# State-space stage: convolution folded into the projection, the step projection multiplied out, state sums two steps behind, and TensorE's other work placed in other half steps

**Trace summary.** The page is one execution under the profiler, slowest core; times in us unless marked ns, Lnnn a source line. Parts: engine busy times, 40 slices in busy tenths (PEclk is TensorE's granted clock), DMA queues, the critical chain, the costliest instruction groups (busy, mean ns, idle before and its releaser), DMA issues. The chain is left out here.

```text
span 2688.1 us, 37988 instructions
## 1 busy us (share of the span) xinstructions
PE 2128.1 (79%) x13727; PEld 803.0 (30%) x13727; DVE 1868.3 (70%) x3014; ACT 1491.8 (55%) x2121; POOL 653.8 (24%) x889
## 2 busy tenths in 40 slices
PE   4489999987989565588778876773899999999974
PEld 2233333332434365123223322221122222222212
DVE  3478888853554343277777777782899999999943
ACT  4336666664555343245445544542377777777774
POOL 0100000000000245365666566662000000000000
PEclk9679999998999777699889989985699999999996
DMA  4531111103000022012122212221011101010003
GB/s 125 152 117 52 44 63 44 50 32 105 1 0 0 17 60 56 25 56 66 56 71 71 67 53 70 75 70 48 26 32 34 39 27 39 27 39 27 27 20 94
DMA packets 126770, 139.63 MB, mean 52 GB/s; under 512 B 31160, under 2 KB 88344, under 8 KB 126240
## 3 DMA queue, kind: packets, MB, share of 16 engines
q1 hardware_dynamic: 124544, 133.10, 16.6%
q0 software_dynamic: 2048, 4.20, 0.5%
HBM read 82.81 MB, written 52.82 MB: 50 GB/s over the span
## 5 line engine op out<-in xcount | busy, mean ns | idle before, releaser
L607 DVE TENSOR_REDUCE m_cat<-ps 128x1 f32<-128x512 f32 (+3 forms) x1824 | 1041.2, 628 | 123.1 <-PE ps L486 72.5
L580 ACT ACTIVATE work<-ps 128x1024 f32<-128x1024 f32 (+3 forms) x896 | 785.3, 932 | 385.8 <-PE ps L516 223.2
L486 PE MATMUL ps<-work 50*128 50x512 bf16 (+3 forms) x1792 | 509.6, 375 | 139.4 <-DMA work<-scratch_q 58.7
L547 PE MATMUL ps<-work 128*32 128x512 f32 (+3 forms) x3584 | 440.5, 564 | 0.7 <-ACT work L580 0.5
L1884 POOL TENSOR_TENSOR work<-work 128x512 f32<-128x512 f32 x256 | 325.1, 1275 | 133.9 <-DVE work L1787 112.1
L486 PEld LDWEIGHTS ps<-work 50*128 50x128 bf16 x1792 | 133.7, 93 | 675.1 <-DVE m_cat L607 522.0
L1547 PE MATMUL ps<-work,w_ident 128*128 128x512 f32 x512 | 294.4, 693 | 49.7 <-POOL work L1884 48.9
L516 PE MATMUL ps<-work 53*128 53x512 bf16 (+3 forms) x1792 | 282.5, 358 | 21.6 <-ACT work L580 13.8
L1673 ACT ACTIVATE ps<-work,a_neg 128x512 f32<-128x512 f32 x256 | 175.9, 688 | 205.3 <-DVE work L1787 202.6
L1775 DVE TENSOR_TENSOR work<-work,ps 128x1024 f32<-128x1024 f32 x128 | 154.2, 1205 | 150.5 <-PE ps L1540 121.1
L628 POOL CAST m_parts<-m_neg 40x128 bf16<-40x128 f32 x48 | 13.7, 285 | 883.2 <-DVE m_neg L619 883.2
(11 more groups left out here) (293 smaller groups left out, 2550.1 us busy)
## 6 DMA issues: line engine op xcount, KB each, us to landing
work<-scratch_c SPq DMA_DIRECT2D x128, 256.0 KB, 3.2
scratch_o<-work SPq DMA_DIRECT2D x64, 256.0 KB, 2.3
work<-scratch_k SPq DMA_DIRECT2D x128, 100.0 KB
work<-scratch_q SPq DMA_DIRECT2D x128, 100.0 KB
scratch_q<-work SPq DMA_DIRECT2D x48, 128.0 KB, 2.4
scratch_k<-work SPq DMA_DIRECT2D x48, 128.0 KB, 2.4
scratch_q<-w_W SPq DMA_DIRECT2D x48, 128.0 KB, 2.8
scratch_k<-w_W SPq DMA_DIRECT2D x48, 128.0 KB, 2.6
```

The source lines that it names most:

```text
L486: mm = nc.tensor.matmul(dst2[par][:, 0:width], q_cols(p, 2 * pr + par, qt * P, P)[rows, :], KP[p][rows, pr, half * CH:half * CH + width], ...
L547: mm = nc.tensor.matmul(OB[32 * j:32 * j + 32, off:CH], VP[p][:, kc, j, :], src, start=(kc == 0), stop=(kc == lastk[qh]))
L580: nc.scalar.activation(EB[slot_at[n]][pr][:, :, off:CH], SB[pr][:, :, off:CH], ACT.Exp, scale=SCALE).then_inc(sems["exp_done"], 1)
L607: nc.vector.tensor_reduce(dst, SA[bank_at(gi, i, par) % 3][:, 0:width], AX.X, ALU.max).then_inc(sems["scores1_read"], 1)
```

**Timings so far.**

| what | value |
|---|---|
| measured time | 2689.47 us, median of 3 (2688.93 to 2695.64) |
| the profiled execution's own time | 2689.9 us |
| its span | 2688.1 us, mean granted TensorE clock 0.895 |
| PE / DVE / ACT / POOL busy over the span | 79% / 70% / 55% / 24% |
| first and last start of a scan (L1787) | 1136.9 us and 1813.2 us |
| L1787, scan, from zero and from a kept state | 128 x 1210 ns and 128 x 1271 ns |
| L1775, product with row B | 128 x 1205 ns |
| L1547, adding of states | 512 records, busy 294.4 us |
| L1884, states times C on POOL | 256 x 1275 ns |
| busy in 1500 to 1600 us: PE / DVE / ACT / POOL | 78.0 / 72.8 / 49.6 / 64.1 us |

**Task.**

```python
h = (h - mu) * rsqrt(var + EPS) * norm_w + norm_b      # 4 x 1024 x 128
xz = h @ in_proj_w                                     # 128 -> 2 * 256
x, z = split(xz, 2, axis=-1)
x = silu(causal_depthwise_conv(x, conv_w, conv_b))     # 4 taps along time
A = -exp(A_log)                                        # 256 x 16
xp = x @ x_proj_w                                      # 256 -> 64 + 16 + 16
dt_r, Bm, Cm = xp[..., :64], xp[..., 64:80], xp[..., 80:]
delta = softplus(dt_r @ dt_proj_w + dt_proj_b)         # 64 -> 256
# for each of the 16 states n, along time:
#   s = exp(delta * A[:, n]) * s + delta * Bm[n] * x ;  y += Cm[n] * s
y = (y + x * D_param) * silu(z)
return y @ out_proj_w
```

**Modification.** The convolution's taps are multiplied into the input projection once, at the start of the stage, so that a unit's convolved half is four products with shifted columns of the normalised input, issued two by two. The two factors of the step projection are multiplied together once as well, so that a unit makes each half with two products of full depth. Both sets of weights are made by new code ahead of unit 0. The state sums go two steps behind the scans, with three product buffers instead of two. ScalarE takes the copy of row parts and the positive part of softplus from VectorE. Several pieces of `pre` and `post` get other half steps, the first piece of `pre` runs as `head` one unit earlier, and the limits of the gate are read in a new list, `late`, one unit later, from h0 in place of the PSUM bank. GpSimd forms DL and DU one step earlier. The diff, cut to its core:

```diff
--- before.py
+++ after.py
...
-        U, SZ, DL, DU, DBU, HS, HC = ([duo(flat, (2 * k + i) * S) for i in range(2)] for k in range(7))
+        U, SZ, DL, DU, DBU, HS = ([duo(flat, (2 * k + i) * S) for i in range(2)] for k in range(6))
+        HC = [duo(flat, k * S) for k in (12, 13, 16)]
-        CONV = flat[:, 16 * S:16 * S + CI * (KC - 1 + CH)].rearrange("p (i n) -> p i n", i=CI)
-        DT = flat[0:DR, 16 * S + 1030:16 * S + 1030 + CH]
+        DT_W = flat[:, 17 * S:17 * S + CI * DI].rearrange("p (i n) -> p i n", i=CI)
+        P_PAD = over1[:, 4 * CH:5 * CH + KC - 1]
-        TAPS = [w["ff_w1"][:, :], w["ff_w2"][:, :, :].rearrange("p m n -> p (m n)")]
+        W_TAP = [at.rearrange("p (t o n) -> p t o n", t=2, o=CI)
+                 for at in (w["ff_w1"][:, :], w["ff_w2"][:, :, :].rearrange("p m n -> p (m n)"))]
+        TAP_DIAG = [DBU[1][:, i, :] for i in range(CI)]
+        DT_LEFT = HS[1][0:DR, 0, 0:DI]
...
             @block.tensor
             def _(pe):
+                def weights():
+                    for i in range(CI):
+                        nc.tensor.matmul(Y[0][0:DR, i * P:(i + 1) * P], w["x_proj_dt"][:, i, :], w["ident"][:, :], start=True,
+                                         stop=True).then_inc(cs["dt_turned"], 1)
+                    for i in range(CI):
+                        pe.wait_ge(cs["tap_diag"], KC * (i + 1))
+                        nc.tensor.matmul(DA[i], w["mean_w"][:, :], TAP_DIAG[i], start=True, stop=True).then_inc(cs["tap_rows"], 1)
+                    pe.wait_ge(cs["dt_left"], 1)
+                    for i in range(CI):
+                        nc.tensor.matmul(Y[1][:, i * DI:(i + 1) * DI], DT_LEFT[:, i * P:(i + 1) * P], w["dt_proj_w"][:, :], start=True,
+                                         stop=True).then_inc(cs["dt_prod"], 1)
+
+                def taps(o, first):
+                    for tap in (first, first + 1):
+                        mm = nc.tensor.matmul(M2, W_TAP[tap // 2][:, tap % 2, o, :], P_PAD[:, tap:tap + CH], start=(tap == 0),
+                                              stop=(tap == KC - 1))
+                    return mm
+
                 def pre(u, at):
...
-                    elif at in ("2b", "3b", "4b", "5a"):
-                        o = ("2b", "3b", "4b", "5a").index(at)
+                    elif at == "2a":
+                        pe.wait_ge(cs["w_tap"], 4)
+                        pe.wait_ge(cs["x_affine"], u + 1)
+                        taps(0, 0)
+                    elif at == "3a":
+                        taps(0, 2).then_inc(cs["inp"], 1)
+                    elif at in ("4a", "5a"):
+                        o = ("4a", "5a").index(at)
+                        pe.wait_ge(cs["in_sb"], 3 * u + o + 1)
+                        nc.tensor.matmul(M2, w["in_proj_w"][:, DI + o * P:DI + (o + 1) * P], P_NRM, start=True,
+                                         stop=True).then_inc(cs["inp"], 1)
+                    elif at == "6a":
+                        pe.wait_ge(cs["in_sb"], 3 * u + 3)
+                        taps(1, 0)
+                    elif at == "7a":
+                        taps(1, 2).then_inc(cs["inp"], 1)
+                    elif at in ("9a", "10b"):
+                        o = ("9a", "10b").index(at)
                         if o == 0:
-                            pe.wait_ge(cs["x_affine"], u + 1)
+                            pe.wait_ge(cs["dt_w"], 1)
+                            pe.wait_ge(cs["u"], 2 * u + 2)
                         else:
-                            pe.wait_ge(cs["in_sb"], 4 * u + o)
-                        nc.tensor.matmul(M2, w["in_proj_w"][:, o * P:(o + 1) * P], P_NRM, start=True,
-                                         stop=True).then_inc(cs["inp"], 1)
-                    elif at in ("6b", "7b"):
-                        i = ("6b", "7b").index(at)
-                        if i == 0:
-                            pe.wait_ge(cs["taps"], CI * KC)
-                            pe.wait_ge(cs["in_sb"], 4 * u + 4)
-                        else:
-                            pe.wait_ge(cs["cv"], u + 1)
-                        for tap in range(KC):
-                            mm = nc.tensor.matmul(M2, TAPS[i][:, tap * P:(tap + 1) * P], CONV[:, i, tap:tap + CH],
-                                                  start=(tap == 0), stop=(tap == KC - 1))
-                        mm.then_inc(cs["conv"], 1)
-                    elif at == "10a":
-                        pe.wait_ge(cs["u"], 2 * u + 2)
+                            pe.wait_ge(cs["sp_pos"], 2 * u + 1)
                         for i in range(CI):
-                            mm = nc.tensor.matmul(M2[0:DR, :], w["x_proj_dt"][:, i, :], U[u % 2][:, i, :], start=(i == 0),
+                            mm = nc.tensor.matmul(M2, DT_W[:, i, o * P:(o + 1) * P], U[u % 2][:, i, :], start=(i == 0),
+                                                  stop=(i == CI - 1))
+                        mm.then_inc(cs["dtp"], 1)
+                    elif at == "11b":
+                        pe.wait_ge(cs["sp_pos"], 2 * u + 2)
+                        for i in range(CI):
+                            mm = nc.tensor.matmul(M2[0:6 * DS, :], w["x_proj_bc"][:, i, :], U[u % 2][:, i, :], start=(i == 0),
                                                   stop=(i == CI - 1))
                         mm.then_inc(cs["xp"], 1)
-                        if u >= 2:
-                            pe.wait_ge(cs["sim_prod"], u - 1)
-                        for i in range(CI):
-                            mm = nc.tensor.matmul(M0[0:6 * DS, :], w["x_proj_bc"][:, i, :], U[u % 2][:, i, :], start=(i == 0),
-                                                  stop=(i == CI - 1))
-                        mm.then_inc(cs["xp"], 1)
-                    elif at == "11b":
-                        pe.wait_ge(cs["dt"], u + 1)
-                        if u >= 2:
-                            pe.wait_ge(cs["sim_kept"], u - 1)
-                            pe.wait_ge(cs["lim_part"], u - 1)
-                        for i, m in enumerate((M2, M1)):
-                            nc.tensor.matmul(m, w["dt_proj_w"][:, i * P:(i + 1) * P], DT, start=True,
-                                             stop=True).then_inc(cs["dtp"], 1)
...
-                def add_state(u, k, i):
-                    pe.wait_ge(cs["hc"], CI * (DS * u + k) + i + 1)
+                def add_state(n, i):
+                    u, k = divmod(n, DS)
+                    pe.wait_ge(cs["hc"], CI * n + i + 1)
                     if k == 0 and u > 0:
                         pe.wait_ge(cs["yy"], CI * (u - 1) + i + 1)
-                    nc.tensor.matmul(Y[i], w["ident"][:, :], HC[k % 2][:, i, :], start=(k == 0),
+                    nc.tensor.matmul(Y[i], w["ident"][:, :], HC[n % 3][:, i, :], start=(k == 0),
                                      stop=(k == DS - 1)).then_inc(cs["y_sum"], 1)
...
+                head(0)
+                weights()
+                for at in SLOTS:
+                    pre(0, at)
+                head(1)
                 row(0, 0)
                 for u in range(UN):
                     for k in range(DS):
+                        n = DS * u + k
                         if k + 1 < DS:
                             row(u, k + 1)
                         for ab in "ab":
-                            if ab == "b" and u + k > 0:
+                            if ab == "b" and n >= 2:
                                 for i in range(CI):
-                                    add_state(*((u, k - 1) if k else (u - 1, DS - 1)), i)
+                                    add_state(n - 2, i)
...
+                            if u + 2 < UN and (k, ab) == (DS - 1, "a"):
+                                head(u + 2)
...
             @block.scalar
             def _(act):
...
                 def pre(u, at):
...
-                    elif at in ("3b", "4b"):
-                        o = ("3b", "4b").index(at)
-                        act.wait_ge(cs["pad"], u + 1)
-                        act.wait_ge(cs["inp"], 4 * u + o + 1)
-                        nc.scalar.copy(CONV[:, o, KC - 1:KC - 1 + CH], M2).then_inc(cs["in_sb"], 1)
-                    elif at in ("5a", "6a"):
-                        o = ("5a", "6a").index(at)
+                    elif at == "3b":
+                        if u >= 2:
+                            act.wait_ge(cs["yy"], CI * (u - 1))
+                        act.wait_ge(cs["inp"], 4 * u + 1)
...
-                    elif at == "7b":
-                        act.wait_ge(cs["conv"], 2 * u + 1)
-                        nc.scalar.activation(U[u % 2][:, 0, :], M2, ACT.Identity, bias=col("conv_b", 0)).then_inc(cs["cv"], 1)
...
+                    elif at in ("9b", "11a"):
+                        i = ("9b", "11a").index(at)
+                        if u > 0:
+                            act.wait_ge(cs["dl"], 2 * u)
+                        act.wait_ge(cs["dtp"], 2 * u + i + 1)
```

(131 more changed lines are left out.)

149 lines of the change are left out of this document (67 added, 82 removed).

**Estimate beforehand.** The prediction took VectorE's waits, for TensorE's rows and GpSimd's DU, to set the pace. Gains of 74 + 12 + 14 less 8 us of costs made 92 us, so 2689.5 - 92 = 2597 us, range 2550 to 2650 us.

**After the run.** The edit saved 2.4% of the run time.

The changed kernel takes 2625.97 us (median of 4 runs, 2622.88 to 2627.72) against 2689.39 us (2688.93 to 2695.64) of the kernel before on the same chip: 63.4 us less, ratio 0.9759, 95% interval 0.9746 to 0.9773. The prediction was 2597 us with a range of 2550 to 2650 us: the direction holds and the time lies in the range, but the gain is two thirds of the 92 us forecast. The span fell from 2688.1 us to 2625.9 us.

The account below looks back on a forecast made before the run.

Parts of the forecast that it names:

- VectorE's waits set the pace of the stage: Whole stage: VectorE has most to do and its waits, for TensorE's rows and GpSimd's DU, set the pace; TensorE is no floor.
- Two thirds of the wait for rows goes, 74 us: Before the product with row B, units 1 to 7: of VectorE's 111.6 us wait for TensorE's row, 74 us goes.
- The late row it picked: Row of B behind one half's four taps, which hold TensorE 3.70 us in one piece; VectorE then idles 3.83 us.
- Half of the wait at the unit borders goes, 12 us: Unit borders, units 1 to 7: DL and DU start a step earlier, taking 12 us off VectorE's 24.2 us wait for GpSimd.
- VectorE loses 2.06 us of work in a unit, 14 us: VectorE in 7 units: losing the copy (0.66 us) and the positive part (1.40 us) saves 14 us.
- The start grows by 4 us: Ahead of unit 0: making the weights there lengthens the start by an estimated 4 us.
- New waits cost 4 us: Bank M2, shared by more pieces in turn: some waits return, put at 4 us.
- ScalarE has room for them: ScalarE can take over VectorE's copy and positive part, 2.06 us in each of 7 units.
- The other side, 2723 us: Rival: short waits on in-order TensorE make each of 112 steps 0.3 us longer; slower by over 0.3% had chance 0.07.

**Why the prediction was right in direction and too high in size.**

**The main cause of the outcome.** The kernel became 63.4 us faster (2689.4 to 2626.0 us) mainly because TensorE, which works in order, no longer meets the finishing work's first pieces before their inputs exist. In the kernel before it stood some 3.6 us in each unit of 512 positions at the output projection, waiting for GpSimd's product with silu(z), and up to 3.4 us at the centring of the residual, and the row of B that VectorE needs came behind. The old kernel with only the output projection, the residual's centring and their variances placed a half to a whole step later took 2642.4 us, 48.1 us less. That run has none of the change's new arithmetic. The change places these pieces later too (1a to 3b, 4a to 7b), and in both kernels the same waits of TensorE go: at these two pieces 28.7 and 14.4 us became 3.5 and 3.5 us, all of it behind the last unit.

Other parts of the change measured little when they were taken back in the changed kernel: the two-step lag of the state sums 8 us, VectorE's work on ScalarE 7 us, the splitting of the taps nothing (2623.6 us). A good part of what is left lies in unit 0, which has no finishing work: it went from 75.2 to 64.3 us, and from 75.2 to 75.1 us with the finishing pieces moved alone.

What is not shown: the finishing pieces weren't put back in the changed kernel, and the folded convolution, the multiplied-out step projection and most other new places of pieces were never tried alone. In the changed kernel the five steps around the finishing pieces (2 to 6 of the 16 of a unit, a step being one state with its row product and two scans) became 4.2 us shorter in a unit, in the old kernel with the pieces moved 7.4 us, so the gains overlap; that 48, 8 and 7 us add up to the whole is no proof that they are independent.

**VectorE's waits set the pace of the stage.** VectorE's waits and busy time account for the gain (62.6 us against the 62.2 us by which the span fell), but such a sum comes out for any engine. What bears on it is that taking VectorE's waits for rows away made the kernel faster (121.1 us became 68.0 us in the run of 2642.4 us), and that VectorE's own work, given back, cost 7 us for 16.5 us of it. So the waits did set the pace, though not in every step.

**Two thirds of the wait for rows goes, 74 us.** In the seven units that the prediction counted it fell by 77 us, from 111.6 us to 34.7 us, so the size held. The reason given for it did not, and that makes the size luck: the prediction credited the split taps and the lagged state sums, and named the four taps in one piece as what makes the row late. Moving the taps alone in the old kernel gave 5.8 us. The lag did what was said of it (TensorE's wait of 48.9 us at the state sums went to 0.5 us), but the kernel without it lost only 8 us. The late row it picked ended step 8 of a unit (7.43 us). That step did come to 3.42 us in the changed kernel, but steps 9 and 11 grew by 5.2 and 2.9 us; moving pieces alone gained most in steps 2 and 5, behind the output projection and the residual's variance.

**Half of the wait at the unit borders goes, 12 us.** It went from 29.3 us to 1.2 us over 8 units. GpSimd forms delta and delta times u a step earlier, which fits, but was not tried alone. The first step of a unit now waits for ScalarE's decays instead: with the parts cast at the end of ScalarE's list waiting 29.9 us in all for GpSimd, step 0 takes 4.69 us where it took 2.43 us. That the cast causes this was read from the timeline and not tried.

**VectorE loses 2.06 us of work in a unit, 14 us.** Its busy time fell by 15.4 us, but given back the work cost 7 us: ScalarE, which took it over, is itself waited for now (28.9 us, and 9.9 us with the work given back).

**The start grows by 4 us.** The first scan started at 1133.6 us, 3.3 us earlier than before, in spite of the weights made ahead of it. Why was not tried.

**New waits cost 4 us.** This is the step that failed. The prediction looked for them at the PSUM bank M2, which more pieces share in turn; they came at ScalarE, and the waits of the scans grew from 19.0 us to 74.0 us. "ScalarE has room for them" was read from its share of the busy time; what matters is the longest stretch in which it can't start a decay. Its Silus with two table loads take 4.75 us in one piece, and the scan behind them waited 3.97 us. With Identity in place of the Silus, and so no table loads, the changed kernel took 2595.8 us, 30 us less; the same edit in the old kernel gave 0.3 us. So the block was there before, hidden behind late rows, and the change laid it bare (the change also moved it from half step 9b to 8a, which was not tried apart). That 2595.8 us is close to the 2597 us forecast is chance, since the terms of that sum missed on both sides.

The Trainium skill, page "ScalarE: Activation LUTs", section "What ACT_TABLE_LOAD costs", gives about 1283 ns for a load, and the trace agrees (1.28 us). The same section of the Trainium skill adds a drain of about 1380 ns for every switch, 2.66 us in all. Here the load starts 0.02 us after the activation ahead has ended, and the activation behind it 1.29 us after the load's start; leaving out two switches shortened that step by 2.84 us and the whole kernel by 3.8 us a unit, where two such sums would be 5.3 us (an estimate from that page). The measurement decides.

**The other side, 2723 us.** The prediction's rival was that spread pieces bring a short wait into nearly every step. They did not: steps 7, 8 and 13 run at 3.4 us. TensorE is still caught once a unit, at the first taps, where it waited 28.0 us in all for GpSimd's affine step.

**What to carry to other kernels.**

In an in-order pipeline of several engines, first list where the engine that feeds the slowest one waits, and for which input; moving such pieces a half to a whole step later takes a few lines, and here it gave 48 us in the old kernel, where the whole change gave 63 us, while shorter pieces gave nothing. Then look at the next engine's longest block that can't be interrupted: a block that costs nothing today (0.3 us) may cost 30 us once the first wait is gone. Busy shares show neither; the length of each step, set beside that of a step without waits, shows both.

**What the runs showed of the hardware.**

After some waits of TensorE the products behind them were slow as well. These are stretches of the changed kernel in unit 3 around the wait for the affine step: window, length, busy of PE, PEld, DVE, ACT and POOL, then the granted clock, the DMA share and GB/s.

```profile
1367.00:1372.00 5.00, 0.82 (x3) 0.30 (x3) 5.00 (x7) 1.05 (x2) 5.00 (x5) 0.90 0.52 160
1372.00:1377.00 5.00, 5.00 (x6) 1.98 (x7) 3.08 (x3) 1.02 (x2) 4.58 (x4) 0.50 0.33 104
1377.00:1384.00 7.00, 7.00 (x18) 3.08 (x17) 3.70 (x3) 1.37 (x3) 3.28 (x3) 0.94 0.19 51
```

TensorE did 0.82 us of work in five, waiting 4.06 us for GpSimd; then the clock stood at 0.50, the lower of its two levels (1.2 GHz of 2.4), and the records behind took about twice as long:

```profile
1371.82 3.75 PE L1511 MATMUL ps<-w_W,w_ff_w 128*128 128x512 f32 x4 [4.06 <-POOL w_W L1904]
...
1378.55 1.88 PE L1511 MATMUL ps<-w_W,w_ff_w 128*128 128x512 f32 x4
...
1378.75 1.22 DVE L1811 TENSOR_TENSOR work<-work,ps 128x1024 f32<-128x1024 f32 x1 [3.67 <-PE ps L1565]
```

The four records of a tap piece took 3.75 us behind the wait and 1.88 us a step later. So such a wait was paid for twice, by its own length and by the slow products behind it. This fits that placing the output projection a step later gave 5.0 us in its step: the wait was 3.6 us on the mean (28.7 us in 8 units), and its four records took 3.53 us in unit 3 of the old kernel and 1.88 us a step later, 1.65 us less. The Trainium skill, page "TensorE: Matmul & The Clock Gate", section "What's actually happening", has the same two levels, the lower one after idling; the trace agrees.
